# Loading the convolution weights for alpha, and x of two images, in smaller pieces over more tiles

**Profile.** How to read it: one execution, slowest core, us unless ns; L and a number is a source line. 1 busy time by engine, 2 the same in 40 slices (tenths; PEclk the granted TensorE clock), 3 DMA queues, 4 the chain that set the end, 5 groups by cost and what they waited for, 6 DMA issues and landing times.

```text
span 1495.7 us, 30749 instructions
## 1 busy us (share of the span) xinstructions
PE 1385.9 (93%) x9164; PEld 825.0 (55%) x9164; DVE 1322.7 (88%) x2204; ACT 1190.0 (80%) x1757; POOL 437.8 (29%) x394
## 2 busy tenths in 40 slices
PE   6999999999999999999999998989999999999920
PEld 2666666666666666666666665654444444444410
DVE  5888899889988998899889998878888888999976
ACT  5888888888888888888888876756777776888866
POOL 4444345434543454345434544210000000000000
PEclk9999999999999999999999999999999999999965
DMA  6998998899888888898888899979999998677789
GB/s 195 193 201 205 212 217 203 210 211 217 203 209 212 217 203 210 212 216 203 209 211 216 203 229 200 210 180 317 334 331 321 331 330 295 222 254 260 260 313 388
DMA packets 654373, 357.55 MB, mean 239 GB/s; under 512 B 603520, under 2 KB 604416, under 8 KB 654080
## 3 DMA queue, kind: packets, MB, share of 16 engines
q1 hardware_dynamic: 654336, 357.10, 87.0%
HBM read 122.69 MB, written 83.89 MB: 138 GB/s over the span
## 4 chain that ended last, share of the span: by engine, by line
PE 85%; DVE 6%; DMA 3%; issue 2%; ACT 2%; SPq 0%; POOL 0%; DVEq 0%; ACTq 0%
PE psum L1203 22%; PE psum L1116 20%; PE psum L1027 14%; PE psum L1028 14%; PE psum L1029 14%; DMA out<-zb 2%; PE psum L1073 2%; DVE p L778 1%; DVE p L774 1%; DMA pT<-p 1%; ACT zb L647 1%; DVE zb L1018 1%; ACT p L543 0%; ACT raw L625 0%; DVE zb L937 0%
## 5 line engine op out<-in xcount | busy, mean ns | idle before, releaser
L774 DVE TENSOR_SCALAR_CACHE_REDUCE p<-psum 128x1024 f32<-128x1024 f32 x256 | 312.3, 1220 | 84.3 <-PE psum L1116 84.2
L1116 PE MATMUL psum<-tp 128*128 128x512 f16 x1536 | 375.1, 380 | 4.6 <-POOL tp L473 4.6
L778 DVE SCALAR_TENSOR_TENSOR p<-p,rden 128x1024 bf16<-128x1024 f32 x255 | 361.0, 1416 | 3.1 <-ACT p L543 2.6
L571 ACT ACTIVATE p<-psum,shift 128x1024 f32<-128x1024 f32 x256 | 284.7, 1112 | 92.3 <-DVE p L774 91.7
L543 ACT ACTIVATE p<-p,rden 128x1024 f16<-128x1024 f32 x256 | 293.9, 1148 | 70.3 <-DVE rden L757 69.0
L1027 PE MATMUL psum<-pT,g 128*128 128x256 f16 x1024 | 279.5, 273 | 23.3 <-issue 21.3
L1029 PE MATMUL psum<-pT,g 128*128 128x256 f16 x1024 | 279.6, 273 | 0.0
L1028 PE MATMUL psum<-pT,g 128*128 128x256 bf16 x1024 | 279.6, 273 | 0.0
L1116 PEld LDWEIGHTS psum<-tp 128*128 128x128 f16 x1536 | 147.9, 98 | 164.7 <-POOL tp L473 4.8
L489 POOL TENSOR_TENSOR y<-y 128x256 f16<-128x256 f32 x127 | 96.7, 761 | 448.5 <-DVE y L720 448.5
L481 POOL TENSOR_TENSOR x<-x 128x512 bf16<-128x512 f32 x126 | 193.9, 1539 | 23.5 <-ACT x L567 23.4
(11 more groups left out here) (151 smaller groups left out, 2277.0 us busy)
## 6 DMA issues: line engine op xcount, KB each, us to landing
xb<-x SPq DMA_DIRECT2D x32, 1024.0 KB, 8.7
z_scratch<-zb SPq DMA_DIRECT2D x32, 1024.0 KB, 10.7
out<-zb SPq DMA_DIRECT2D x64, 512.0 KB, 3.0
x<-x SPq DMA_DIRECT2D x31, 1024.0 KB, 5.8
xb<-z_scratch SPq DMA_DIRECT2D x44, 512.0 KB, 4.7
y_scratch<-y SPq DMA_DIRECT2D x32, 512.0 KB, 2.9
yb<-y_scratch SPq DMA_DIRECT2D x32, 512.0 KB, 5.8
words<-z_scratch SPq DMA_DIRECT2D x17, 512.0 KB, 5.5
```

The source lines that it names most:

```text
L571: eng.activation(p32[:, t % 2], S[t % 2].rearrange("p a n -> p (a n)"), ACT.Exp, bias=shift[:, t % 2:t % 2 + 1], scale=SCORE_F, accum_out= ...
L774: eng.tensor_scalar(p32[:, t % 2], S[t % 2].rearrange("p a n -> p (a n)"), -SCORE_F, None, ALU.mult, ALU.min, accum_out=shift[:, t % 2:t % ...
L778: eng.scalar_tensor_tensor(p16_lo[:, nt % RING], p32[:, nt % 2], rden[:, nt % 2:nt % 2 + 1], p16[:, nt % RING, 0], op0=ALU.mult, op1=ALU.s ...
L1116: last = eng.matmul(S[t % 2][:, h], tp16[:, par, 0, stat, rows], tp16[:, par, 1, mov, h * HALF:(h + 1) * HALF], start=(stat == 0 and mov = ...
```

**Old kernel.**

| What | Value |
|---|---|
| Median of 3 runs | 1493.81 us (1491.89 to 1498.42) |
| Profiled execution, its own time | 1497.46 us |
| Its span in the profile | 1495.7 us |
| TensorE busy | 1385.9 us (93%) |
| VectorE busy | 1322.7 us (88%) |
| ScalarE busy | 1190.0 us (80%) |
| GpSimd busy | 437.8 us (29%) |
| DMA queue of the kernel's transfers | 87.0% of 16 engines' span |
| Mean granted TensorE clock | 0.976 |

**Computes.**

```python
# layer 0, per image: xf is x as (256 channels, 1024 pixels)
g_x, theta_x, phi_x = conv1x1(xf, Wg, bg).T, conv1x1(xf, Wth, bth).T, conv1x1(xf, Wph, bph)
f = einsum('bnc,bcm->bnm', theta_x, phi_x)            # 1024 x 1024
y = einsum('bnm,bmc->bnc', softmax(f, axis=-1), g_x)
wy = conv1x1(y.T, Ww, bw)
z = batchnorm(wy) * gamma + beta + x                  # mean, variance over images and pixels
# layer 1
alpha = mean(abs(w), axis=(1, 2, 3))                  # w is (256, 256, 3, 3), float32
conv = conv3x3(sign(z), alpha * sign(w))
out = batchnorm(conv) * gamma1 + beta1 + z
```

**Patch.** The load of `w_cout` moves from tiles 4 to 7 of image B - 4 (four pieces of 576 KB) to all eight tiles of images B - 6 and B - 5 (sixteen pieces of 144 KB). The load of `x` for the first two images of the convolution stage moves from tile 2 of images B - 3 and B - 2 (1,024 KB each) to the even tiles of images B - 4 and B - 3 (four pieces of 256 KB each). The turns written out behind the loop become seven instead of five, and two waits get the new counts.

```diff
-            pairs(eng, -2, B, emit, peel_front=4, peel_back=5)
+            pairs(eng, -2, B, emit, peel_front=4, peel_back=7)
...
+            def load_x_part(b, part):
+                k, cols = part // 2, slice((part % 2) * HALF, (part % 2 + 1) * HALF)
+                eng.dma_start(xb[:, b, k, cols], x_v[b, :, k, cols]).then_inc(xb_loaded[b], 16)
...
-                    if isinstance(b, int) and b == B - 4 and t >= 4:
-                        k, cols = (t - 4) // 2, wcols((t - 4) % 2, 2)
-                        eng.wait_ge(conv_w_ready, 4)
+                    if isinstance(b, int) and b in (B - 6, B - 5):
+                        k, cols = b - (B - 6), wcols(t, NT)
+                        if (k, t) == (0, 0):
+                            eng.wait_ge(conv_w_ready, 4)
                         eng.dma_start(wconv[:, k, cols], w_cout[k * P:(k + 1) * P, cols]).then_inc(wcout_loaded, 16)
 
-                    if isinstance(b, int) and b in (B - 3, B - 2) and t == 2:
-                        load_x(b - (B - 3), b - (B - 3))
+                    if isinstance(b, int) and b in (B - 4, B - 3) and t % 2 == 0:
+                        load_x_part(b - (B - 4), t // 2)
...
-                            eng.wait_ge(wcout_loaded, 64)
+                            eng.wait_ge(wcout_loaded, 16 * KT * NT)
...
-                        eng.wait_ge(xb_loaded[par], 16 * (n + 1))
+                        eng.wait_ge(xb_loaded[par], 16 * (n + 4))
```

**Estimate beforehand.** The prediction took TensorE to bound steady images and VectorE the last images building convolution weights. Its terms, -4.7 - 1.3 + 1.7 = -4.3 us, gave 1,489.5 us from 1,493.8, with a range of 1,483 to 1,497 us.

**Outcome.** New time over old: 1.0070, so slower.

| | before | after |
|---|---|---|
| Median | 1495.27 us (5 runs, 1491.89 to 1498.42) | 1505.10 us (5 runs, 1501.31 to 1510.26) |
| Profiled execution: time, span | 1497.46, 1495.7 us | 1510.26, 1508.5 us |
| TensorE busy, mean granted clock | 1385.9 us, 0.976 | 1393.1 us, 0.971 |
| VectorE busy | 1322.7 us | 1322.9 us |

The ratio after to before is 1.0070, 95% interval 1.0049 to 1.0092, so the change costs about 10 us. The work is the same; TensorE is busy 7.2 us longer at a lower mean clock. The profiled execution of after was the slowest of its five: it is 12.8 us longer than the one of before, and 3.3 us of that lie ahead of image 26, where both kernels do the same.

What follows compares the result with a forecast made beforehand.

Steps and rivals of the forecast that it cites:

- TensorE sets the pace of a normal image, VectorE that of image 28: Steady state, 836 to 866 us: TensorE busy 29.87 of 30 us; 866 to 897 us: VectorE busy 30.71 of 31 us.
- The added pieces cost 0.5 to 0.6 us in each of three images, 1.7 us in all: Two steady images and the one after them carry added loads; lost slack was estimated to cost 1.7 us in all.
- Small pieces hold up a transpose only briefly: Pieces of 144 KB in the two steady images were claimed to delay a transpose only briefly, supporting the 0.5 to 0.6 us.
- The stall at the end of image 28 gives 4.7 us: Late transposes around the last two 576 KB weight pieces, then half clock at 908 to 912 us: 4.7 us removed.
- The stall near the second load of `x` gives 1.3 us: After the 1,024 KB load of x at 945.64 us VectorE loses 2.6 us; half, 1.3 us, was expected back.
- The way to a slower kernel that the forecast named: Added loads saturate the DMA queue in three images, a 4.7 us gap each, less 6 us gained: about 1,502 us; chance 0.07.

**Why the forecast of a small gain was wrong.**

The main cause is that the second load of the convolution weights moved out of an image in which VectorE was the limit and stayed busy through it, into two images (26 and 27) in which TensorE was the limit and the DMA queue had next to no time to spare behind the load of the next `x`. Among kernels with the same seven turns written out, the one that loads a ninth of the bytes, in the new place, took 1496.7 us, the one with the load in its old place 1499.6 us, and the one with the load in its new place and pieces 1504.4 us. So its other eight ninths cost 2.9 us where they were, and 7.7 us where they went. By the medians the 10 us add up so: about 4 us for the written-out turns (1495.4 us before, 1499.6 us), 5 us for the weights, and 1 us or so for the `x` pieces (1505.1 us for the full change), which is within the noise. The parts of the stage, one profiled execution each, have the weights first too. The last column runs from the start of image 26 to the first store of `z`.

| Kernel | Images 26 + 27 | Image 28 | Image 29 | Sum | To first `z` |
|---|---|---|---|---|---|
| before | 59.3 us | 37.9 us | 33.2 us | 130.4 us | 204.3 us |
| only seven turns written out | 60.2 us | 38.1 us | 31.7 us | 130.0 us | 205.4 us |
| seven turns, weights small in image 28 | 60.5 us | 38.2 us | 33.5 us | 132.2 us | 207.2 us |
| seven turns, weights large in 26 and 27 | 65.9 us | 34.9 us | 32.0 us | 132.8 us | 207.1 us |
| seven turns, weights small in 26 and 27 | 67.9 us | 34.4 us | 33.5 us | 135.8 us | 210.8 us |
| the full change | 69.1 us | 34.9 us | 32.8 us | 136.8 us | 212.8 us |
| seven turns, a ninth of the weight bytes in 26 and 27 | 61.3 us | 34.4 us | 32.0 us | 127.7 us | 200.8 us |
| seven turns, weights large and `x` pieces in image 28 | 60.1 us | 43.9 us | 33.9 us | 137.8 us | 210.2 us |

The change moved the weights and also cut them small. In the last column the move alone adds 1.7 us to the kernel with seven turns, the cutting alone 1.8 us, and both together 5.4 us; by the whole times both alone are near the noise (ratios 1.0049 and 1.0042 against 1.0024). That the bytes in images 26 and 27 cost time is shown; how the cost divides between place and size is not.

Point by point:

- **TensorE sets the pace of a normal image, VectorE that of image 28**: right. TensorE is busy 29.57 of 29.80 us in image 26 before; without added loads image 28 takes 34.4 us, with VectorE busy 34.05 us.
- **The added pieces cost 0.5 to 0.6 us in each of three images, 1.7 us in all**: this is the step that failed. Images 26 and 27 grew by 4.7 and 5.1 us; only in image 28, with the `x` pieces, was the cost as small as that (34.9 us, against 34.4 us with only the weights moved). The forecast took the DMA share of a normal image, 0.87, for 3.9 us of idle time that pieces could fill anywhere. But the queue's idle time does not lie behind the 1,024 KB load of the next `x`: in the kernel before the share is 1.13 in the 4 us there. With a ninth of the bytes the transpose there took 4.94 us to issue and landed after 7.0 us, and TensorE waited 0.9 us at most; with all of them it took 6.16 us and landed after 8.2 us, TensorE stood 3.0 us, and its clock fell to 0.68 in the stretch behind. Part of the lateness builds up over the pieces around it: that transpose left the issuing engine 14.4 us into the image with a ninth of the bytes, and 16.2 us into it with all. The bytes are the cause and not the issues: with the same issues and a ninth of the bytes the pair fell from 67.9 to 61.3 us.
- **Small pieces hold up a transpose only briefly**: not borne out. At the same place pieces of 144 KB cost no less than pieces of 576 KB, and in the traces more: 67.9 against 65.9 us in images 26 and 27, and 71.7 against 69.8 us in images 28 and 29 when they stand in image 28.
- **The stall at the end of image 28 gives 4.7 us**: the term was too large. VectorE's idle time there was 4.7 us in the profile before, but 3.3 us in the kernel that only has more turns written out. The move of the weights shortened image 28 by 3.7 us and images 28 and 29 together by 1.9 us, since VectorE is the limit in image 28 with or without the load. Even to leave out most of the load saved the whole kernel only 2.9 us.
- **The stall near the second load of `x` gives 1.3 us**: this rested on one execution, and no run shows the gain. Image 30, which has that load, took 34.3 us in the profile before, but 30.3 to 31.7 us in the five kernels that keep the load and have seven turns written out. Whether the stall comes and goes, or went with the written-out turns, is not shown.
- **The written-out turns were not in the sum.** With them alone the ratio was 1.0024 (1.0009 to 1.0039), some 4 us. Their profile has 1.1 us more in images 26 to 28. The chip loads more code there: the two instruction queues move 12 and 9 packets between 800 and 1030 us, against 8 and 7 before. That this is the cost is not shown.
- **The way to a slower kernel that the forecast named** (late transposes and half clock in the images with added loads, 1,502 us) is what happened, in images 26 and 27. The forecast gave it a chance of 0.07, though it had the share of 0.87 and an example of the stall before it. That it named 1,502 us and 1505.1 us was measured is in part luck: its sum has no written-out turns, three stalls of 4.7 us, and 6 us gained that no run shows in full.

On the clock, what TensorE did before it fell is in the rows: 3.0 us without `pT`, then a granted 0.68 over 4 us, which mixes full speed (2.4 GHz) and half (1.2 GHz); a matmul with `pT` takes up to 421 ns in this image, against 273 ns at most in the kernel with a ninth of the bytes. The Trainium skill, "TensorE: Matmul & The Clock Gate" (Part 1: The HAM clock gate), says that the gate sets the array to half rate after idleness; by that rule a late transpose costs more than its own wait. The trace agrees: the clock falls behind the 3.0 us, and VectorE's longest wait is 4.2 us.

On the size of pieces, the Trainium skill, "DMA: Bandwidth & Descriptors" (Bandwidth), advises large transfers and gives lower efficiency for small ones, measured on loads that GpSimd issues. The traces of these loads, issued by SyncE, agree in direction: sixteen pieces took 2.0 us more than four over images 26 and 27, in one profiled execution of each.

What stays open: how the cost of the weights divides between place and size; where the 4 us of the written-out turns lie; and the end of the stage, where the profile of after has 24.2 us between the last transpose of `y` and the first store of `z`, against 20.7 us before. The kernel with the turns alone has 24.0 us there, and the five other kernels with the same turns 21.9 to 24.2 us. All are longer than before, so part of the cost of the turns may lie there; but image 30 is shorter in all of them, and with one profiled execution each and this spread it is not shown.

**What to carry to other kernels.**

Before a load is moved, ask in both places what sets the pace: 2.36 MB cost 2.9 us in an image where VectorE was the limit, and 7.7 us, in smaller pieces, in two where TensorE waited on DMA transposes. Where images overlap, compare the sum over the next image too: a stretch can get shorter because its work moved on. A DMA share of 0.87 is no reserve of 13% when one program order holds the latency-critical transposes and a 1 MB load; look at the longest issue of a transpose and who waits behind it. A change that needs more written-out turns should be timed against a kernel that has only those turns.

**What the runs showed of the hardware that was not expected.**

- A transpose issue takes longer behind a bulk load: the median issue of a `pT` transpose before is 1.6 us. In image 27 it took 3.7 us behind a 1,024 KB load alone, 4.94 us behind the same load and a 16 KB piece, and 6.16 us behind the load and a 144 KB piece. It began later in the first two cases; from the start of the load's issue to the end of the transpose's it was 5.7, 6.6 and 7.4 us.
- Two more turns of straight-line code, with the same work and the same loads, cost 0.24% (0.09 to 0.39%). The DMA share of the first turn behind the loop was 0.99 for the same transfers that took 0.86 inside it. The cause is not shown.
